# A graph layer's edge loop: 36 rows a turn fetched by SyncE for 32, numbers loaded 18 at a time for 8, and another order of the last quad

## The edit

SP's turn takes 36 rows, in two halves of 18; each half loads 18 node numbers into registers with one instruction and then issues 18 row fetches. The table of numbers is laid out by turns, 101 rows of 36 numbers. The tiles that SP fetches rise from 25 to 28, placed by the new rate, and POOL's gathers fall by as many. In the last two quads, the last quad's second layer goes to the bank `PX[0]` instead of `PW`, without the wait for the products of two quads before; the additions of the last two quads to `AG` both come in one step, behind the last quad's products; and the products are counted tile by tile for the sums.

```diff
-ROWS = 32
-NH = (NCH - 3 - 2) * ROWS // TILE
-HQ = {18 + (j + 1) * TILE * CHQ // ROWS: j for j in range(NH) if 18 + (j + 1) * TILE * CHQ // ROWS < NQ - 2}
+ROWS = 36
+TURNS = NCH - 3
+HQ = {18 + -(-(j + 1) * TILE // ROWS) * CHQ: j for j in range((TURNS - 2) * ROWS // TILE)}
+HQ = {q: j for q, j in HQ.items() if q < NQ - 2}
 HQ[NQ - 2] = len(HQ)
...
-        SI = sb("SI", [NH, TILE], i32)
+        SI = sb("SI", [TURNS, ROWS], i32)
...
+        def weights(q):
+            return PX[0] if q == NQ - 1 else PW[q % 2]
...
-            def fetch(a, b):
-                n = a
-                while n < b:
-                    j, p = n // TILE, n % TILE
-                    m = min(8 - n % 8, b - n)
-                    if p == 0 and j >= HT_N:
-                        e.wait_ge(s_sc, HAND[j - HT_N] + 1)
+            def fetch(turn):
+                for h in range(0, ROWS, ROWS // 2):
+                    n0 = turn * ROWS + h
+                    if n0 >= END:
+                        return
                     _, at = nc.values_load_multi_w_load_instructions(
-                        SI[j:j + 1, p:p + m], engines=[mybir.EngineType.SP], min_val=0, max_val=NODES - 1,
+                        SI[turn:turn + 1, h:h + ROWS // 2], engines=[mybir.EngineType.SP], min_val=0, max_val=NODES - 1,
                         skip_runtime_bounds_check_because="src holds node numbers, which are below NODES")
-                    for i, v in enumerate(at):
-                        e.dma_start(HT[j % HT_N][p + i:p + i + 1, :], xp[bass.ds(v, 1), :]).then_inc(s_r[j % HT_N], 16)
-                    n += m
+                    for n, v in zip(range(n0, END), at):
+                        j, p = n // TILE, n % TILE
+                        if p == 0 and j >= HT_N:
+                            e.wait_ge(s_sc, HAND[j - HT_N] + 1)
+                        e.dma_start(HT[j % HT_N][p:p + 1, :], xp[bass.ds(v, 1), :]).then_inc(s_r[j % HT_N], 16)
...
-                fetch(min(END, (k - AT_N) * ROWS), min(END, (k - AT_N + 1) * ROWS))
+                fetch(k - AT_N)
...
-                pair += [i - 4] if NQ - 2 <= i - 4 < NQ else []
+                pair += [NQ - 2, NQ - 1] if i == NQ + 2 else []
...                                   # VectorE: products; the additions of step NQ + 2 now stand behind them
-                        ins = e.scalar_tensor_tensor(out=G, in0=PW[q % 2][0:p, k * D:(k + 1) * D],
+                        ins = e.scalar_tensor_tensor(out=G, in0=weights(q)[0:p, k * D:(k + 1) * D],
...
-                        if q == NQ - 1 and k == n - 2:
+                        if q == NQ - 1 and k < n - 1:
                             ins.then_inc(s_mp, 1)
...                                   # TensorE: second layer
-                    P = PW[q % 2]
-                    if q >= 2:
+                    P = weights(q)
+                    if 2 <= q < NQ - 1:
                         e.wait_ge(s_m, q - 1)
...                                   # TensorE: sums
                     if q < NQ - 1:
-                        e.wait_ge(s_m, q + 1)
-                    else:
-                        e.wait_ge(s_mp, 1)
+                        e.wait_ge(s_m, q + 1 if q >= NQ - 2 else q + 2 - q % 2)
...
-                        if q == NQ - 1 and k == n - 1:
+                        if q == NQ - 1 and k < n - 1:
+                            e.wait_ge(s_mp, k + 1)
+                        elif q == NQ - 1:
                             e.wait_ge(s_m, q + 1)
```

More of the change, by code:

```diff
@@ L715, in _, with adds @@
                 pair = [q for q in (i - 6, i - 5) if i % 2 == 0 and 0 <= q < NQ - 2]
-                pair += [i - 4] if NQ - 2 <= i - 4 < NQ else []
+                pair += [NQ - 2, NQ - 1] if i == NQ + 2 else []
                 at = [e.value_load(BI[0:1, quad(q)[0] // QT:quad(q)[0] // QT + 1], min_val=0, max_val=NODES - 1)
                       for q in pair]
[L719 to L724, removed]
+                def adds():
+                    for q, base in zip(pair, at):
+                        e.wait_ge(s_sc, q + 1 if q >= NQ - 2 else q + 2 - q % 2)
+                        if q:
+                            e.wait_ge(s_ac, q)
+                        A = AG[:, bass.ds(base, WIN)]
+                        e.tensor_tensor(A, A, sums(q), ALU.add).then_inc(s_ac, 1)
+                if i != NQ + 2:
+                    adds()
                 q = i - 2
@@ L748, in _ @@
                             e.wait_ge(s_t[k], 16)
-                        ins = e.scalar_tensor_tensor(out=G, in0=PW[q % 2][0:p, k * D:(k + 1) * D],
+                        ins = e.scalar_tensor_tensor(out=G, in0=weights(q)[0:p, k * D:(k + 1) * D],
                                                      scalar=CC[0:p, t0 + k:t0 + k + 1], in1=G,
                                                      op0=ALU.mult, op1=ALU.mult)
-                        if q == NQ - 1 and k == n - 2:
+                        if q == NQ - 1 and k < n - 1:
                             ins.then_inc(s_mp, 1)
                     ins.then_inc(s_m, 1)
+                if i == NQ + 2:
+                    adds()
                 if 0 <= i - FLAG_STEP - 2 < NFL:
@@ L1028, in tiles, with turns @@
         return _np.ascontiguousarray(a.reshape(NT, TILE).T)
+    def turns(a, n, m):
+        a = a.reshape(-1)[:n * m]
+        return _np.concatenate([a, _np.zeros(n * m - len(a), a.dtype)]).reshape(n, m)
     g = {k: _np.asarray(v) for k, v in inputs.items()}
@@ L1049 @@
         "src_a": _np.ascontiguousarray(tiles(g["src"]).T[[q * QT + 1 for q in A_HAND]]),
-        "src_h": _np.ascontiguousarray(tiles(g["src"]).T[[quad(q)[0] for q in HAND]]),
+        "src_h": turns(tiles(g["src"]).T[[quad(q)[0] for q in HAND]], TURNS, ROWS),
         "zero": _np.zeros((NWIDE * WIDE,), _np.float32),
```

## The computation

```python
h   = relu(layernorm(x))
xp  = h @ lin1_w                                  # 12500 x 128
C   = 0.5 * (cos(edge_weight * PI / 10) + 1)
W   = (ssp(edge_attr @ mlp_w1 + mlp_b1) @ mlp_w2 + mlp_b2) * C[:, None]   # 212500 x 128
agg = segment_sum(xp[src] * W, dst, 12500)
out = x + ssp(agg @ lin2_w + lin2_b) @ lin_w + lin_b
# ssp(v) = softplus(v) - log(2)
```

## Baseline

| | us |
|---|---|
| median of 3 runs (lowest, highest) | 3244.33 (3234.06, 3245.32) |
| the profiled execution | 3230.67 |
| its span | 3228.8 |
| busy PE / DVE / ACT / POOL | 1561.9 / 1083.1 / 927.3 / 1525.6 |
| mean granted TensorE clock, share of full speed | 0.679 |
| chain that ended last: SP's queue | 51% |
| the same: issue | 37% |

### Its profile

The page is one execution under the profiler, slowest core; times in us unless marked ns, Lnnn a source line. Parts: engine busy times, 40 slices in busy tenths (PEclk is TensorE's granted clock), DMA queues, the critical chain, the costliest instruction groups (busy, mean ns, idle before and its releaser), DMA issues.

```text
span 3228.8 us, 56157 instructions
## 1 busy us (share of the span) xinstructions
PE 1561.9 (48%) x12878; PEld 1263.0 (39%) x12879; DVE 1083.1 (34%) x3359; ACT 927.3 (29%) x1545; POOL 1525.6 (47%) x1617
## 2 busy tenths in 40 slices
PE   1536454544554445444454444454553444444547
PEld 1534343433443433433443333343443333333445
DVE  1733333323332233333333332232332323322336
ACT  0643322222222222222232222322222222222234
POOL 7145454545454445445454454454544544544540
PEclk6867666766666766666666676676666766666669
DMA  4422212122121122112212122112122211111211
GB/s 134 168 92 52 56 50 56 50 56 54 51 59 52 50 55 56 51 52 58 54 49 57 52 53 56 53 51 57 52 54 55 53 52 53 52 53 51 57 51 45
DMA packets 121150, 190.78 MB, mean 59 GB/s; under 512 B 36128, under 2 KB 68892, under 8 KB 120688
## 3 DMA queue, kind: packets, MB, share of 16 engines
q0 software_dynamic: 51584, 105.75, 12.8%
q1 hardware_dynamic: 63088, 79.85, 8.2%
q10 hardware_dynamic: 6144, 1.59, 0.2%
HBM read 174.24 MB, written 12.80 MB: 58 GB/s over the span
## 4 chain that ended last, share of the span: by engine, by line
SPq 51%; issue 37%; another core or an unknown queue 3%; ACT 2%; PE 2%; ACTq 2%; DVE 2%; DMA 0%; DVEq 0%
SPq L410 42%; SPq L406 7%; ACTq L557 2%; SPq L352 2%; ACT XG L474 1%; PE PW L844 1%; PE PA L863 0%; ACT TB L576 0%; PE PX L827 0%; DVE XG L749 0%; DVEq L717 0%; DMA XR<-x 0%; DVE TB L633 0%; DVE SCR L612 0%
## 5 line engine op out<-in xcount | busy, mean ns | idle before, releaser
L452 POOL DMA_INDIRECT XG<-xp_scratch,IX x1548 | 1464.7, 946 | 1594.6 <-PE PA L863 1068.7
L713 DVE SCALAR_TENSOR_TENSOR TB<-PX,TB 128x512 f32<-128x512 f32 x416 | 286.7, 689 | 1369.2 <-ACT TB L576 1072.0
L570 ACT ACTIVATE TB<-PX 128x512 f32<-128x512 f32 x416 | 247.4, 595 | 1574.0 <-issue 591.5
L844 PEld LDWEIGHTS PW<-W,TB 128*128 128x128 f32 x3322 | 624.1, 263 | 28.4
L844 PE MATMUL PW<-W,TB 128*128 128x128 f32 x3322 | 617.7, 348 | 0.0
L827 PE MATMUL PX<-AT,W 51*128 51x256 f32 x1662 | 335.1, 538 | 571.8 <-DMA AT<-attr_t 518.8
L841 PE MATMUL PW<-BPB,ones 128*128 128x512 bf16 x416 | 209.0, 502 | 747.1 <-DVE XG L749 503.5
L749 DVE SCALAR_TENSOR_TENSOR XG<-PW,CC,XG 128x128 f32<-128x128 f32 x1612 | 453.5, 342 | 53.8 <-remote 51.4
L827 PEld LDWEIGHTS PX<-AT,W 51*128 51x128 f32 x1662 | 196.8, 256 | 639.2 <-DMA AT<-attr_t 538.1
L863 PE MATMUL PA<-OH,XG 128*64 128x64 f32 x6432 | 362.9, 269 | 172.7 <-issue 172.4
L863 PEld LDWEIGHTS PA<-OH,XG 128*64 128x64 f32 x6432 | 309.9, 178 | 225.8 <-issue 213.2
(11 more groups left out here) (96 smaller groups left out, 537.0 us busy)
## 6 DMA issues: line engine op xcount, KB each, us to landing
HT<-xp_scratch SPq DMA_DIRECT2D x3092, 0.5 KB
HA<-xp_scratch ACTq DMA_DIRECT2D x3072, 0.5 KB
AT<-attr_t SPq DMA_DIRECT2D x206, 200.0 KB
XG<-xp_scratch,IX POOLq DMA_INDIRECT x1548, 2.5
AG<-zero SPq DMA_DIRECT2D x1, 6400.0 KB
xp_scratch<-XG SPq DMA_DIRECT2D x24, 256.0 KB, 2.2
XR<-x SPq DMA_DIRECT2D x24, 256.0 KB, 3.2
out<-XR SPq DMA_DIRECT2D x24, 256.0 KB, 2.5
```

The lines of the kernel that those rows point to most:

```text
L452: e.indirect_dma_start(XG[q % XG_N][0:p, k * D:(k + 1) * D], None, xp, bass.IndirectOffsetOnAxis(ap=IX[0:p, t0 + k:t0 + k + 1], axis=0)).t ...
L570: e.activation(T[:, 0:w], PX[q % X1_N][:, 0:w], ACT.Abs).then_inc(s_ab, 1)
L713: e.scalar_tensor_tensor(out=T[:, 0:w], in0=PX[q % X1_N][:, 0:w], scalar=0.0, in1=T[:, 0:w], op0=ALU.max, op1=ALU.add).then_inc(s_h, 1)
L844: ins = e.matmul(P[0:p, k * D:(k + 1) * D], TB[q % TB_N][:, k * TILE:k * TILE + p], W2[:, :], start=False, stop=(k == n - 1), skip_group_c ...
```

## A guess before measuring

The prediction took SP's instruction stream to bound the edge loop. Added rows 157, less gathers 3, loads 15 and tail 2, gave +137 us: 3,375 us, between 3,285 and 3,440 us 8 times in 10.

## Timing with the edit

The kernel now needs 11.9% more time.

The changed kernel took 3623.16 us (median of 9 runs, 3613.12 to 3630.39) beside 3237.26 us for the kernel before: a ratio of 1.1189, 95% interval 1.1169 to 1.1208, or +386 us. The profiled execution has a span of 3628.8 us and a mean granted clock of 0.655 (0.679 before). The forecast was slower, but by 137 us; the time lies far above its range.

The account below looks back on a forecast made before the run.

Parts of the forecast that it names:

- What bounds the kernel: Edge loop: SP's instruction stream sets the pace; POOL stands still 357 of 1,000 us, SP itself waits little.
- The price of the added rows: SP's row fetches: 384 more rows in the same 97 turns at 0.41 us each, +157 us.
- The price of a load of 18 numbers: SP's loads of numbers: a straight line from 0.301 us for one and 0.784 us for 8 gives 1.47 us.
- A second, smaller part of the step: SP's loads of numbers in all: 317 us before, 293 us after, of which 15 us are taken off.
- Fewer gathers and the tail: POOL's gathers: three of 1,548 vanish, at most 3 us; last quad's second layer in its own bank, 1 to 2 us.
- How much of the load time shows: SP's loads: some of the saving hides while POOL slows SP anyhow, so only 15 us are taken off.
- The sum: Whole kernel: 157 - 3 - 15 - 2 = +137 us, predicted as 3,375 us.
- The way to the other side: SP's loads: 18 numbers cost no more than 8, 193 loads save 158 us; about 3,238 us; within 0.5% 0.07, faster 0.10.

## Review

### Why the time rose by 386 us where 137 were forecast

**What bounds the kernel: right.** The forecast took SP's instruction stream for the limit, since SP stood in no wait in the loop, while POOL and TensorE did. Everything that lengthened SP's turn lengthened the kernel, and shortening it shortened the kernel: with 32 rows a turn as before, and two aligned loads of 16 numbers for four of 8, it took 2.3% less.

**The price of the added rows: near enough.** 384 rows more at 0.41 us, what a row costs while POOL rests, were forecast at 157 us, and not the 0.88 us that a turn of 28.3 us gives on average. With 36 rows a turn and the numbers still 8 at a time, the kernel was 206 us slower than before; the chain has 8.1% of 3487.1 us for its loads, 282 us for 236, and less these 46 us that is 160 us, 0.42 us a row. With 36 rows and two aligned halves it was 204 us slower, less 50 us more of loads 154 us, 0.40 us a row. Set against the kernel of 32 rows with aligned halves, the one of 36 with aligned halves gives 8.8% (1.0629 / 0.9772), 277 us; less 102 us more of loads that is 0.46 us a row. If only 70% of the load time shows, the three are 0.45, 0.44 and 0.54 us. So a row cost 0.40 to 0.54 us, which is not settled further, and not 0.88. The traces bear out the reason as well: of the rows that SP issued with no load behind them, 1,366 had a gather running in their time in the kernel before, and 1,217 to 1,384 in the four kernels of 36 rows. The added rows fell where POOL rested.

**The price of a load of 18 numbers: wrong, and it is the main cause of the miss.** A load of 18 numbers that does not start at a multiple of 16 bytes takes 4.05 us, and one such load a turn makes 181 of the 386 us. The forecast drew a straight line from 0.301 us for one number, on VectorE's queue, to 0.784 us for eight, on SP's, and took 1.47 us for any 18. The trace has 1.68 us for the first load of a turn and 4.05 us for the second. That is 5.73 us a turn for 2.94, 271 us in 97 turns; the forecast was short by 249 us. The cause of the 4.05 us is where the second half lies: byte 72 of its table row, not a multiple of 16. With the second half moved to byte 128 of a longer table row and nothing else changed, its load took 1.68 us and the kernel fell from 1.119 to 1.063 of the kernel before. With 32 rows a turn, where no row was added, a second half of 16 numbers at byte 72 for byte 64 made 163 us. With eight starts in one kernel, those at 80, 96, 112 and 128 bytes were fast, those at 72, 76, 88 and 104 slow. Neither the number of rows, nor the place in the turn, nor the count of 18 makes it. The kernel before never met it: its starts were multiples of 8 numbers, 32 bytes.

A second, smaller part of the step failed too. The forecast multiplied the median of 0.784 us, with its gap, by 387 loads to get 317 us before, and had the loads fall by 24 us. But these loads lasted 3 to 1396 ns, and on the chain that ended last they had 236 us before (L406), line by line:

```profile
by line: SPq L410 41.9%; issue 36.8%; SPq L406 7.3%; another core or an unknown queue 2.5%; ACTq L557 1.9%; SPq L352 1.7%; ACT XG L474 0.6%; PE PW L844 0.5%; PE PA L863 0.5%; ACT TB L576 0.5%; PE PX L827 0.4%; DVE XG L749 0.4%; DVEq L717 0.
```

In the changed kernel they have 544 us, and with both halves aligned 286 us: 50 us more than before, where 15 us less had been counted. These 65 us and the 181 us of the one start make 246 of the 249 us that the forecast was short.

The Trainium skill (Runtime: NRT & Kernel Launch, Instruction fetch mechanics) puts a TENSOR_LOAD at about 200 ns for each register, also where many are loaded at once; it speaks of the loads that the runtime adds, and the loads here read a table in SBUF. The unaligned ones come near it: 4.05 us for 18 numbers and 3.68 us for 16 are 0.23 us for each. The aligned ones don't: 0.784 us for 8, 1.27 us for 16 and 1.68 us for 18 are 0.08 to 0.10 us for each.

**Fewer gathers and the tail: right, and too small to matter.** Three gathers of 1,548 are gone. From VectorE's step on the last full chunk of nodes to the end of the span the kernel took 3228.8 - 3211.1 = 17.7 us before and 3628.8 - 3613.4 = 15.4 us after, 2.3 us less for 1 to 2 forecast. That step on the chain, in the kernel before and then in the one after:

```profile
3211.10 0.32 DVE TF L772
```

```profile
3613.41 0.32 DVE TF L786
```

No kernel undid the tail alone, so this is read from the traces only. The diff also lets TensorE's sums of an even quad wait for the products of the next one, all through the loop (`q + 2 - q % 2`). No run has that alone either; the kernel of 32 rows with aligned halves holds it, and took 2.3% less than the kernel before.

**How much of the load time shows.** The forecast counted 15 of the 24 us that it had the loads save, 62%, and took the rest as hidden where POOL's gathers slow SP anyhow. The runs show a like share: moving the second half to an aligned place took 258 us off the loads on the chain and 181 us off the time (70%), and with 32 rows a turn it was 236 us and 163 us (69%). That the rest hides under the gathers was only argued; no run took the gathers away.

**The sum.** 3244.33 us, the time before as it stood ahead of the forecast, and 137 us are 3,381 us and not 3,375; the 6 us change nothing in the miss.

**The way to the other side** that the forecast named, a load of 18 as cheap as one of 8, did not come about even aligned, with 1.68 us for 0.78, so that the 193 loads saved gave no time back.

So the 386 us are made of some 181 us for one load a turn that starts off a multiple of 16 bytes, and some 204 us for four rows more a turn, some 154 us of it the rows and some 50 us their loads, which even aligned give nothing back.

### What to carry to other kernels

Where a sequencer that issues DMAs row by row sets the pace, its registers' loads are part of the price: lay the table so that each load starts at a multiple of 16 bytes. A count of 16 may also be better than 18, as the two numbers more cost 0.41 us; that a multiple of four is what helps was not shown. Look at the durations of that one instruction case by case, since a median of 2154 ns hid one of 1.7 us and one of 4.1, and take what it costs from its share of the chain, since in the kernel before 387 times the median of 0.784 us is 303 us, for 236 us on the chain. The unequal sizes that a changed count brings (18 for 16) can cost more than the count saves. And don't give more work to the engine without a wait to relieve one that waits.

### What the runs showed of the hardware

- A load of numbers from SBUF into SP's registers took 0.78 us for 8, 1.27 us for 16 and 1.68 us for 18 from a multiple of 16 bytes, and 3.68 us for 16 and 4.05 us for 18 from byte 72. The aligned figures fit groups of four at (1.27 - 0.78) / 2 = 0.245 us and two single numbers at about 0.2 us; that is a reading of five durations, and how the loads are carried out wasn't seen.
- With 18 numbers in one kernel the start alone decided: 76, 88 and 104 bytes were as slow as 72, and 80, 96 and 112 as fast as 128.
- A row fetch cost SP 0.41 us while POOL rested, in every kernel. On the chain of the kernel after, a row in a stretch of gathers is two pieces of 0.7 us:

```profile
1925.48 0.69 SPq L417
1926.16 0.70 issue
1926.90 0.71 SPq L417
1927.60 0.70 issue
```
